# A routed FFN, attention and FFN block: table positions read four at a time, and a newly written order

## The chip, the cores and the metric

The kernel runs on one core of one Trainium2 chip. The metric is device time in microseconds (us) of one execution. The time before is the median of three runs, 914.29 us (911.71 to 915.51). One more execution was taken by the profiler: 918.61 us, with a span of 916.8 us from its first to its last instruction. All views of the trace are of that one execution.

## The reference, cut to what matters

`x` is 8 sequences of 512 tokens of 256 numbers, 4096 tokens in all. The block adds to it half of a routed feed-forward network (FFN), then sparse causal attention, then half of the same FFN again:

```python
x = x + 0.5 * _L0_ffn_ref(_layernorm(x), gate_w, w1, w2, w3)
x = x + _L0_attn_ref(_layernorm(x), W_q, W_k, gain, bias, log_mix, log_scale)
x = x + 0.5 * _L0_ffn_ref(_layernorm(x), gate_w, w1, w2, w3)

# the FFN: 8 experts, each token takes the two with the highest gate
weights, idx = top_k(softmax(xf @ gate_w.T), 2)       # the two weights sum to 1
x1 = silu(xf @ w1[e].T);  x3 = xf @ w3[e].T           # 256 -> 512
out = (x1 * x3) @ w2[e].T                             # 512 -> 256
result = sum over the token's two experts of weight * out

# the attention: each token sees the 8 earlier tokens that are most alike to it
A = the top 8 of x @ x.T below the diagonal
attn = softmax(where(A, q @ k.T / sqrt(32), -1e9))
delta = gelu((mix * x + (1 - mix) * attn @ x) * gain + bias) * scale
```

The reference computes all experts for all tokens and picks two. The kernel computes only those two.

## The kernel before

**Tiles.** Tokens are sorted by expert in DRAM. The normalized token, as 256 high and 256 low float16 numbers, is scattered by GpSimd (POOL) into a list of its expert in `hs`. A list is worked off in tiles of 128 rows. There are 71 tiles in each FFN, 142 in all, and tile `n` counts through both: 0 to 70 are the first FFN, 71 to 141 the second. Which expert and which row of `hs` a tile has is known only at run time. VectorE works it out into a table of 71 rows (`TAB`, one tile's expert and first row in each partition), step `table`. There are five tables, since tiles can start before all tokens are routed: the first FFN's tiles 0 to 8 use the first, 9 to 70 the second, and the second FFN has three, from tiles 71, 96 and 112 on.

**Steps of one tile**, with the engine, the line and the names that the trace shows:

- `load` (SyncE, SP): reads the tile's first row out of the table into a register (L914), then issues a transposing DMA of 128 rows of `hs` into `t_ht` (L921). It waits until tile n-3 has let go of its buffer.
- `which` (TensorE, PE): reads the tile's expert into a register (L1052).
- `up` (PE, L1061): twice 6 matmuls of 512 columns, into two PSUM banks.
- `tanh` (ScalarE, ACT, L1189), `gate` (VectorE, DVE, L1583), `high` (ACT, L1198), `glow` (DVE, L1589): silu, the product, and its split into two float16 parts `t_gp`. Where the buffer lies in the weights' tile, it is shown as `t_W`.
- `gt` (SP, L939): a transposing DMA of these parts into `t_gh` (or `t_W`). The first ones also wait until all weights are split.
- `down` (PE, L1073): 12 matmuls of 256 columns; `evict` (ACT, L1205); `store` (SP, L947): a DMA to `ys`.

A token's two results come back by `fetch` (POOL, L871: two indirect DMAs for each 128 tokens, 64 for an FFN) and `join` (DVE, L1598). Each fetch needs the stores of all tiles that can hold its tokens; in the second FFN the fetches of the first 24 of 32 token tiles need the store of tile 125.

**Ahead of the tiles** stand the norms, the routers (`rtop`, `rsel`, `rank`, `rpos`, then `scatter` on POOL, L850) and the splitting of the weights into two float16 parts in 24 pieces: `wh` on ACT (L1139) and `wl` on DVE (L1358). `scale` works out their scaling factors: `scale(1)` for the 16 pieces that `up` needs, `scale(2)` for the 8 that `down` needs. The nine `pads` (SP, L928 and L932) write zeros behind the lists; each but the first reads its place from `PADI` (L931). Tile 9 is the first that needs all pads and all scatters of the first FFN.

**The attention** works on the 8 sequences one after the other, each in 4 rows of 128 tokens, beside the tiles. Its transposes (`ht`, `pt`, `turn`) go through SP too.

**The order.** Nothing is scheduled at run time. `ORDER` is a text of 2900 letters; each is a kind of step (`KINDS`), and `Plan.run` takes the next step of that kind. Each engine then gets its own steps in that order and runs them strictly one after the other, with semaphore waits in between. So an instruction that waits holds up all that is behind it on its engine, and a DMA that is issued by SP waits behind all that SP has before it.

Of the kernel before, what the change touches and what calls it, by code (L numbers as in the profile page):

```python
# [1712 lines left out]
```

## Time and profile before

| | before |
|---|---|
| median of 3 runs | 914.29 us |
| the profiled execution | 918.61 us |
| its span | 916.8 us |
| mean granted TensorE clock | 0.929 of full speed |
| PE busy | 720.1 us (79%) |
| DVE busy | 579.0 us (63%) |
| ACT busy | 507.3 us (55%) |
| POOL busy | 349.6 us (38%) |

PE, DVE, ACT and POOL have busy times in the profile. SP computes nothing, so it has none; its instructions (`SPq`) are seen by line, with their durations, and in the chain of waits. That chain is the work that ended last, followed back from the last instruction: at each step to what released it, or to the instruction before it on its engine. "Idle before" is the time in which an engine stood still ahead of an instruction, with the name of what ended it.

### The profile page before, as it was taken

What the parts mean: (1) busy time and instruction counts of PE and PEld (TensorE: products, weight loads), DVE (VectorE), ACT (ScalarE), POOL (GpSimd) and SP (SyncE); (2) the same over time, 40 slices, a digit from 0 to 9 for tenths busy, and PEclk for the clock granted to TensorE, in tenths of its full rate; (3) what the DMA queues carried; (4) which work ended last, traced back from release to release, by engine and by line L of the source; (5) the groups of instructions that cost most, each with busy time, mean ns of one, the idle gap of its engine ahead of it and who ended that gap; (6) DMA issues with size and microseconds to landing.
All of it is one profiled execution on the core that took longest, in us unless ns stands there. A gap on an engine that the chain in (4) does not pass through costs nothing.

```text
span 916.8 us, 17617 instructions
## 1 busy us (share of the span) xinstructions
PE 720.1 (79%) x4672; PEld 431.0 (47%) x4672; DVE 579.0 (63%) x1652; ACT 507.3 (55%) x950; POOL 349.6 (38%) x378
## 2 busy tenths in 40 slices
PE   2732538988979898989788997889888698988961
PEld 2621214545446454555445554555555354544530
DVE  6769636632667787968778796896753323335754
ACT  5666523442448876869587876868623233332320
POOL 4578730000520536254544536160611000007774
PEclk9955769999999999999999999999999989999985
DMA  9942346555795689787797679886776556569997
GB/s 338 411 161 74 118 110 135 124 114 130 156 164 116 117 138 186 139 175 152 152 186 136 154 139 200 136 172 117 157 140 147 140 122 125 110 129 206 225 188 252
DMA packets 322088, 146.49 MB, mean 160 GB/s; under 512 B 289872, under 2 KB 310992, under 8 KB 321232
## 3 DMA queue, kind: packets, MB, share of 16 engines
q1 hardware_dynamic: 308848, 99.22, 53.0%
q0 software_dynamic: 13152, 46.15, 17.9%
q8 instruction: 48, 0.79, 0.4%
q14 instruction: 40, 0.33, 0.1%
HBM read 33.89 MB, written 41.94 MB: 83 GB/s over the span
## 4 chain that ended last, share of the span: by engine, by line
SPq 24%; PE 23%; DMA 14%; DVE 12%; POOL 10%; issue 10%; ACT 7%; POOLq 0%; ACTq 0%; DVEq 0%
PE B L1061 12%; SPq L921 7%; PE B L1073 6%; SPq L939 6%; SPq L914 4%; POOL t_hp L871 4%; POOL t_s L871 4%; DMA t_ph<-t_p 3%; SPq L947 3%; DVE t_W L1358 3%; DMA t_s<-ys,t_POSY 2%; POOL hs L850 2%; DMA t_ht<-hs 1%; DMA t_W<-t_W 1%; SPq L964 1%
## 5 line engine op out<-in xcount | busy, mean ns | idle before, releaser
L1061 PE MATMUL B<-t_W,t_ht 128*128 x1704 | 403.9, 387 | 56.9 <-DMA t_ht<-hs 27.2
L1061 PEld LDWEIGHTS B<-t_W,t_ht 128*128 128x128 f16 x1704 | 167.6, 99 | 244.3 <-issue 85.6
L1583 DVE SCALAR_TENSOR_TENSOR t_th<-B,t_K,t_th 128x512 f32<-128x512 f32 x142 | 106.2, 748 | 139.2 <-PE B L1061 93.6
L1073 PE MATMUL B<-t_W,t_gh 128*128 x1140 | 148.5, 282 | 30.5 <-DMA t_gh<-t_gp 22.4
L871 POOL DMA_INDIRECT t_hp<-ys,t_POSY x64 | 63.9, 998 | 256.6 <-DMA ys<-t_W 238.3
L850 POOL DMA_INDIRECT hs<-t_s,t_POS x112 | 116.6, 1041 | 84.4 <-DVE t_POS L1486 54.2
L1073 PEld LDWEIGHTS B<-t_W,t_gh 128*128 128x128 f16 x1140 | 110.9, 100 | 70.0 <-issue 44.3
L1189 ACT ACTIVATE t_th<-B,t_K 128x512 f32<-128x512 f32 x142 | 96.5, 682 | 74.6 <-PE B L1061 60.5
L1205 ACT ACTIVATE t_W<-B 128x256 f32<-128x256 f32 x142 | 53.2, 376 | 132.5 <-PE B L1073 90.1
L1198 ACT ACTIVATE t_gp<-t_th 128x512 f16<-128x512 f32 x95 | 59.4, 626 | 63.7 <-DVE t_th L1583 36.9
L1589 DVE TENSOR_TENSOR t_gp<-t_th,t_gp 128x512 f16<-128x512 f32 x95 | 66.9, 704 | 43.5 <-ACT t_gp L1198 43.1
L1073 PE MATMUL B<-t_W 128*128 x564 | 71.1, 277 | 9.5 <-DMA t_W<-t_W 8.1
L871 POOL DMA_INDIRECT t_s<-ys,t_POSY x64 | 64.0, 999 | 19.5 <-issue 19.2
L1073 PEld LDWEIGHTS B<-t_W 128*128 128x128 f16 x564 | 54.1, 99 | 27.6 <-issue 15.8
L837 POOL TENSOR_TENSOR t_ve<-t_ve,t_mhalf 128x4 f32<-128x4 f32 x24 | 26.3, 1096 | 104.2 <-DVE t_ve L1398 104.1
L1158 ACT ACTIVATE t_hp<-t_X,t_ve 128x256 f32<-128x256 f32 x96 | 49.6, 589 | 19.0 <-DVE t_ve L1404 18.9
L880 POOL TENSOR_TENSOR t_hp<-t_hp,t_W 128x256 f32<-128x256 f32 x32 | 26.3, 821 | 85.7 <-DVE t_hp L1661 85.6
L1198 ACT ACTIVATE t_W<-t_th 128x512 f16<-128x512 f32 x47 | 29.4, 626 | 31.4 <-DVE t_th L1583 17.9
L1589 DVE TENSOR_TENSOR t_W<-t_th,t_W 128x512 f16<-128x512 f32 x47 | 32.4, 688 | 20.4 <-ACT t_W L1198 20.3
L1598 DVE SCALAR_TENSOR_TENSOR t_X<-t_s,t_CW,t_X 128x256 f32<-128x256 f32 x64 | 30.7, 484 | 17.8 <-DMA t_s<-ys,t_POSY 16.5
L1125 PE MATMUL B<-t_s,t_ph 128*128 128x256 f16 x240 | 31.5, 273 | 10.6 <-DMA t_ph<-t_p 9.9
L1411 DVE TENSOR_TENSOR t_s<-t_hp,t_s 128x256 f16<-128x256 f32 x88 | 35.1, 450 | 4.4 <-ACT t_s L1168 4.4
(202 smaller groups left out, 901.1 us busy)
## 6 DMA issues: line engine op xcount, KB each, us to landing
ys<-t_W SPq DMA_DIRECT2D x142, 128.0 KB
t_W<-wk POOLq DMA_DIRECT2D x6, 2048.0 KB, 18.6
t_X<-x SPq DMA_DIRECT2D x8, 512.0 KB, 7.0
out<-t_X SPq DMA_DIRECT2D x7, 512.0 KB, 4.5
hs<-t_ph SPq DMA_DIRECT2D x18, 128.0 KB, 1.7
t_ht<-hs SPq DMA_TRANSPOSE x142
hs<-t_s,t_POS POOLq DMA_INDIRECT x112
t_gh<-t_gp SPq DMA_TRANSPOSE x95
```

The source lines that it names most:

```text
L850: eng.indirect_dma_start(hs_d[L], bass.IndirectOffsetOnAxis(ap=POS[:, k, t:t + 1], axis=0), S16[slot][:, j % 4, :], None).then_inc(d_sc[sl ...
L871: eng.indirect_dma_start(yg[:, k, :], None, ys_d[L][0:128 * last + 128, :], bass.IndirectOffsetOnAxis(ap=POSY[:, k, tile:tile + 1], axis=0 ...
L921: eng.dma_start(HT[n % 3][:].rearrange("p (a b) -> p a b", a=4), hs_d[L][bass.ds(row, 128), :], transpose=True).then_inc(d_in[n % 3], 16)
L939: eng.dma_start(GH[n % 3][:, :, :].rearrange("p a (b c) -> p (a b) c", c=128), GP[n % 3][:, :, :].rearrange("p a b -> p (a b)"), transpose ...
L1061: t = eng.matmul(B[b][:], HT[n % 3][:, (2 * hl + db) * 128:(2 * hl + db) * 128 + 128], W16[:, bass.ds(expert[n] * 4096 + (db * 2048 + wl * ...
L1073: t = eng.matmul(B[b][:, 0:256], GH[n % 3][:, gl, fb * 128:fb * 128 + 128], W16[:, bass.ds(expert[n] * 2048 + (W2OFF + wl * 1024 + fb * 25 ...
L1158: eng.activation(hp[:, j, :], X[:, t0 + j, :], ACT.Identity, bias=ve[:, 2, j:j + 1], scale=ve[:, 1, j:j + 1]).then_inc(s_hp, 1)
L1189: eng.activation(TH[n % 2][:], B[b][:], ACT.Silu, scale=K[:, 0:1]).then_inc(free[b], 1)
L1198: eng.activation(GP[n % 3][:, 0, :], TH[n % 2][:], ACT.Copy).then_inc(s_gh, 1)
L1205: eng.activation(YO[n % 3], B[b][:, 0:256], ACT.Copy).then_inc(free[b], 1)
L1583: eng.scalar_tensor_tensor(out=th[:], in0=B[b1][:], scalar=K[:, 7:8], in1=th[:], op0=ALU.mult, op1=ALU.mult).then_inc(free[b1], 1)
L1589: eng.tensor_tensor(gp[:, 1, :], th[:], gp[:, 0, :], ALU.subtract).then_inc(s_gl, 1)
```

## The change

It has three parts.

1. **The table's positions go through one row.** After each table a new step `line` on SP sends the column of first rows of those tiles that use this table to one partition (`LINE`), by a small DMA of its own. A new step `rows` reads up to four of them (two for the first tiles) with one instruction into four registers, ahead of the loads that use them. There are 38 such groups for the 142 tiles. `load` then only takes its register. The two instructions that checked the value's bounds are gone. On PE `which` still reads one value for each tile, without that check. The eight places in `PADI` are read together, ahead of the second pad; their check stays.
2. **`ORDER` is another text**, with the two new kinds in it (2943 steps, 5 `line` and 38 `rows` more).
3. `MO`, a tile of ones, now lies in a buffer that is used later, which only saves memory.

The core of the diff; of `ORDER` one line stands for all:

```diff
+    "))B))tB%fe))Bt%fezYYKLK($LtY%fe))YBt))$KLKLYB%Yt++$$qx%w+K+++fLepvK$YLD$K+fY!!!!++LK+e+$L$+-V+Y+qYxwu!!!++Kz"
...
+def tile_groups(seq):
+
+    groups = []
+    for n, (L, j) in enumerate(seq):
+        g = groups[-1] if groups else ()
+        if g and len(g) < (2 if n < 3 else 4) and seq[g[0]][0] == L and table_for(L, seq[g[0]][1]) == table_for(L, j):
+            g.append(n)
+        else:
+            groups.append([n])
+    return groups
...
+            P.streams.append(line(L, k))
...
                     n, = key
                     L, j = seq[n]
                     k = use["tab", n]
-                    tab = TAB[L][k]
-                    e.wait_ge(s_tab, nth("table", L, k))
-                    row = eng.value_load(tab[j:j + 1, 1:2], min_val=0, max_val=SPARE)
+                    row = first[n]
...
+                elif kind == "line":
+                    L, k = key
+                    e.wait_ge(s_tab, nth("table", L, k))
+                    j = listed[key]
+                    eng.dma_start(LINE[L][0:1, j[0]:j[-1] + 1], TAB[L][k][j[0]:j[-1] + 1, 1:2]
+                                  ).then_inc(d_line[L][k], 16)
+                elif kind == "rows":
+                    n, = key
+                    L, j = seq[n]
+                    k = use["tab", n]
+                    e.wait_ge(d_line[L][k], 16)
+                    _, regs = nc.values_load_multi_w_load_instructions(
+                        LINE[L][0:1, j:j + len(group[n])], engines=[mybir.EngineType.SP], min_val=0, max_val=SPARE,
+                        skip_runtime_bounds_check_because="the table's rows are cut off at the spare one")
+                    first.update(zip(group[n], regs))
...
-                        e.wait_ge(s_padi, L + 1)
-                        row = eng.value_load(PADI[0:1, i - 1:i], min_val=0, max_val=SPARE - 128)
-                        eng.dma_start(hs_d[L][bass.ds(row, 128), :], zrow).then_inc(d_pad, 16)
+                        if i == 1:
+                            e.wait_ge(s_padi, L + 1)
+                            _, ends = nc.values_load_multi_w_load_instructions(
+                                PADI[0:1, 0:8], engines=[mybir.EngineType.SP], min_val=0, max_val=SPARE - 128)
+                        eng.dma_start(hs_d[L][bass.ds(ends[i - 1], 128), :], zrow).then_inc(d_pad, 16)
...
-                    expert[n] = eng.value_load(TAB[L][k][j:j + 1, 0:1], min_val=0, max_val=7)
+                    expert[n] = nc.values_load(
+                        TAB[L][k][j:j + 1, 0:1], engines=[mybir.EngineType.PE], min_val=0, max_val=7,
+                        skip_runtime_bounds_check_because="the table counts the lists that end before a position")
```

What the change moves is seen in the order in which instructions stand on an engine. Line numbers differ: 921 before is 949 now (`load`), 939 is 984 (`gt`), 947 is 992 (`store`), 1358 is 1405 (`wl`), 1583 and 1589 are 1630 and 1636 (`gate`, `glow`).

**SP where the first tiles start.** The first `gt`, which waits until all weights are split (`s_wl`), and what is queued behind it. Before:

```order
L939 DMA_TRANSPOSE t_gh0<-t_gp0 128x8x128 [waits s_wl,s_gl]
L931 TENSOR_LOAD t_PADI
L931 ISA x2
L932 ISA
L932 DMA hs0<-t_ph0 128x512
L914 TENSOR_LOAD t_tab00
L914 ISA x2
L921 ISA [waits s_x3]
L921 DMA_TRANSPOSE t_ht1<-hs0 128x4x128
```

Now:

```order
L962 TENSOR_LOAD t_line0
L949 ISA [waits s_x3]
L949 DMA_TRANSPOSE t_ht0<-hs0 128x4x128
L949 ISA [waits s_x3]
L949 DMA_TRANSPOSE t_ht1<-hs0 128x4x128
L984 DMA_TRANSPOSE t_gh0<-t_gp0 128x8x128 [waits s_wl,s_gl]
L949 ISA [waits s_x3]
L949 DMA_TRANSPOSE t_ht2<-hs0 128x4x128
L984 DMA_TRANSPOSE t_gh1<-t_gp1 128x8x128 [waits s_gl]
```

The load of tile 4 (`t_ht1`) stood behind the first `gt` and stands ahead of it now; the pads went behind the first four `gt`.

**DVE where the weights are split.** `t_tab` is the table's result, L1358 (L1405 now) a piece `wl`, L1308 the begin of `scale(2)`, the others the first tiles' `gate` and `glow`. Before:

```order
L1541 CAST t_tab<-t_TR 71x1
L1543 SCALAR_TENSOR_TENSOR t_TR<-t_jio,t_TR 71x1
L1546 TENSOR_SCALAR t_tab<-t_TR 71x1
L1548 SCALAR_TENSOR_TENSOR t_TN<-t_TA,t_EB 128x64
L1358 SCALAR_TENSOR_TENSOR t_W<-t_W,t_SC 128x1024 x4
L1308 TENSOR_TENSOR t_p<-B,t_identf 128x128
```

Now:

```order
L1630 SCALAR_TENSOR_TENSOR t_th<-B,t_K,t_th 128x512
L1636 TENSOR_TENSOR t_gp<-t_th,t_gp 128x512
L1405 SCALAR_TENSOR_TENSOR t_W<-t_W,t_SC 128x1024 x2
L1636 TENSOR_TENSOR t_gp<-t_th,t_gp 128x512
L1405 SCALAR_TENSOR_TENSOR t_W<-t_W,t_SC 128x1024 x2
L1630 SCALAR_TENSOR_TENSOR t_th<-B,t_K,t_th 128x512
L1405 SCALAR_TENSOR_TENSOR t_W<-t_W,t_SC 128x1024 x2
L1630 SCALAR_TENSOR_TENSOR t_th<-B,t_K,t_th 128x512
L1636 TENSOR_TENSOR t_W<-t_th,t_W 128x512
L1556 TENSOR_SCALAR t_NTI<-B 128x8
```

The second table stood ahead of the last twelve pieces of the weights and begins (L1556) behind all of them now; `scale(2)` went from behind piece 15 to behind piece 3.

**SP in the second FFN**, tiles without attention beside them. Before:

```order
L914 TENSOR_LOAD t_tab12
L914 ISA x2
L921 ISA [waits s_x3]
L921 DMA_TRANSPOSE t_ht2<-hs1 128x4x128
L939 DMA_TRANSPOSE t_W<-t_W 128x8x128 [waits s_y,s_gl]
L914 TENSOR_LOAD t_tab12
L914 ISA x2
L921 ISA [waits s_x3]
L921 DMA_TRANSPOSE t_ht0<-hs1 128x4x128
```

Now:

```order
L962 TENSOR_LOAD t_line1
L992 DMA ys1<-t_W 128x256 [waits free4]
L984 DMA_TRANSPOSE t_gh0<-t_gp0 128x8x128 [waits s_y,s_gl]
L949 ISA [waits s_x3]
L949 DMA_TRANSPOSE t_ht1<-hs1 128x4x128
L992 DMA ys1<-t_W 128x256 [waits free5]
L984 DMA_TRANSPOSE t_gh1<-t_gp1 128x8x128 [waits s_y,s_gl]
L949 ISA [waits s_x3]
L949 DMA_TRANSPOSE t_ht2<-hs1 128x4x128
```

Each load had three instructions ahead of its own two; now one read stands ahead of four loads.

## Rows read from the trace of the kernel before

**Rows 1.** Stretches: us; busy of PE, PEld, DVE, ACT, POOL; PE clock; DMA share, GB/s.

```profile
153.60:262.40 108.80, 97.61 (x576) 55.69 (x576) 51.50 (x127) 45.61 (x85) 17.27 (x17) 0.98 0.69 139
262.40:680.60 418.20, 365.83 (x2383) 221.37 (x2383) 322.81 (x965) 310.39 (x601) 172.97 (x183) 0.98 0.76 150
680.60:825.20 144.60, 126.33 (x753) 72.21 (x751) 50.30 (x102) 48.11 (x93) 8.35 (x10) 0.98 0.61 129
```

**Rows 2.** The chain of waits in 153.6 to 825.2, shares by line.

```profile
by line: PE B L1061 13.8%; SPq L921 9.3%; issue 8.6%; SPq L939 7.9%; PE B L1073 7.8%; SPq L914 5.2%; DMA t_ph<-t_p 4.4%; SPq L947 3.6%; DMA t_W<-t_W 1.9%; SPq L964 1.8%; PE B L1086 1.8%; DMA t_ph<-t_s 1.7%; PE B L1100 1.6%; DMA t_ht<-hs 1.5
```

**Rows 3.** Waits of SP in 153.6 to 825.2: total us, times, longest.

```profile
SPq L939 <- DVE t_gp L1589: 25.8, 17, 4.4
...
SPq L57 <- DVE t_s L1411: 0.7, 1, 0.7
```

**Rows 4.** SP's instructions by line: ns min/median/max, first and last start.

```profile
L914 SPq TENSOR_LOAD <-t_tab x142: 265/466/1671, 35.8 to 867.7; - x142
L914 SPq FUSED_REGOPS  x142: 152/159/178, 36.3 to 868.4; - x142
L914 SPq SEQ_ASSERT  x142: 18/18/33, 36.6 to 868.6; - x142
...
L921 SPq DMA_TRANSPOSE t_ht<-hs x142: 1188/1202/2401, 55.4 to 868.7; - x142
...
L939 SPq DMA_TRANSPOSE t_gh<-t_gp x95: 1232/1260/4287, 121.7 to 882.7; - x95
...
L947 SPq DMA_DIRECT2D ys<-t_W x142: 319/572/1458, 143.7 to 897.5; - x142
...
L931 SPq TENSOR_LOAD <-t_PADI x16: 264/286/982, 100.5 to 737.0; - x16
...
L932 SPq DMA_DIRECT2D hs<-t_ph x16: 342/354/778, 101.2 to 737.8; - x16
```

**Rows 5.** Timeline of DVE at the start: start us, us, instruction, [idle before <-releaser].

```profile
50.46 0.16 DVE L1404 SCALAR_TENSOR_TENSOR t_ve<-t_mv,t_ve 128x4 f32<-128x4 f32 x1 [4.95 <-POOL t_ve L837]
...
62.08 0.17 DVE L1404 SCALAR_TENSOR_TENSOR t_ve<-t_mv,t_ve 128x4 f32<-128x4 f32 x1 [3.00 <-POOL t_ve L837]
...
89.41 0.28 DVE L1509 TENSOR_SCALAR t_NTI<-B 128x8 int32<-128x8 f32 x2
...
93.58 4.97 DVE L1358 SCALAR_TENSOR_TENSOR t_W<-t_W,t_SC 128x1024 f16<-128x1024 f32 x4
...
105.18 0.29 DVE L1310 TENSOR_REDUCE t_M<-B 128x1 f32<-128x128 f32 x1 [6.43 <-PE B L993]
...
119.14 2.46 DVE L1358 SCALAR_TENSOR_TENSOR t_W<-t_W,t_SC 128x1024 f16<-128x1024 f32 x2
```

**Rows 6.** Timeline of PE at the start.

```profile
98.80 6.28 PE L1061 MATMUL B<-t_W,t_ht 128*128 x18 [12.24 <-DVE t_W L1358]
...
128.20 6.94 PE L1061 MATMUL B<-t_W,t_ht 128*128 x18 [14.70 <-DMA t_ht<-hs]
134.98 1.47 PE L1073 MATMUL B<-t_W,t_gh 128*128 x12
...
153.56 2.76 PE L1061 MATMUL B<-t_W,t_ht 128*128 x12 [1.47 <-DMA t_ht<-hs]
```

**Rows 7.** Timeline of SP at the start: first `gt`, load of tile 4.

```profile
121.67 1.26 SPq L939 DMA_TRANSPOSE t_gh<-t_gp  x1
...
125.44 1.22 SPq L921 DMA_TRANSPOSE t_ht<-hs  x1
```

**Rows 8.** Timeline of POOL at the end: first and last of 64 gathers.

```profile
825.15 0.99 POOL L871 DMA_INDIRECT t_hp<-ys,t_POSY  x1 [132.79 <-DMA ys<-t_W]
...
907.54 0.95 POOL L871 DMA_INDIRECT t_s<-ys,t_POSY  x1 [0.31 <-issue]
```

**Rows 9.** DMA issues: small transfers, KB each, us from issue to landing.

```profile
t_W<-gain SPq DMA_DIRECT2D x1, 128.0 KB, 2.1
...
t_lg<-lg SPq DMA_DIRECT2D x1, 1.0 KB, 10.3
```

More of the change, by code:

```diff
@@ L242, in make_plan @@
     N = len(seq)
+    groups = tile_groups(seq)
+    head = {n: g[0] for g in groups for n in g}
     def of(name, leases):
@@ L441, in tile, with line, rows @@
         return Want(kind, key, after, **more)
+    def line(L, k):
+        yield Want("line", (L, k))
+    def rows():
+        for i, g in enumerate(groups):
+            L, j = seq[g[0]]
+            yield tile("rows", (g[0],), (("line", (L, table_for(L, j))),) + ((("load", (groups[i - 1][0],)),) if i else ()))
     def loads():
@@ L450, in loads @@
             after += (("pads", (L, 8)),) if KNOWN[L][k] == NT else ()
+            after += (("rows", (head[n],)),)
             yield tile("load", (n,), after + ((("up", (n - 3, 1)),) if n >= 3 else ()))
@@ L496, in make_plan @@
     P.run([prepare(), final(), first_routers(), tables(0), tables(1), sums(), scales(), split(), split2(),
-           scalars(), loads(), whiches(), ups(), downs(), tanhs(), gates(), highs(), glows(), turned(),
+           scalars(), rows(), loads(), whiches(), ups(), downs(), tanhs(), gates(), highs(), glows(), turned(),
            evicts(), stores()])
@@ L542, in macaron_kernel @@
         MD = sb("MD", [2, 2], F32)
-        MO = sb("MO", [2, 128], F32)
         MP = sb("MP", [128, 4], F32)
@@ L588, in macaron_kernel @@
         TAB = [[sb(f"tab{l}{k}", [NJ, 2], I32) for k in range(len(KNOWN[l]))] for l in range(2)]
+        LINE = [sb(f"line{l}", [1, NJ], I32) for l in range(2)]
+        listed = {key: [j for j in range(NJ) if table_for(key[0], j) == key[1]]
+                  for key in ((l, k) for l in range(2) for k in range(len(KNOWN[l])))}
+        group = {g[0]: g for g in tile_groups(seq)}
         S16.append(sb("hta", [128, 4, 512], F16))
@@ L592, in macaron_kernel @@
         QS, KS = QK
+        MO = QS[0:2, 0:256].bitcast(F32)
         SIMS = sb("sim", [128, 1024], F32)
@@ L623, in macaron_kernel @@
         d_o = sem("d_o")
+        d_line = [[sem(f"d_line{l}{k}") for k in range(len(KNOWN[l]))] for l in range(2)]
         s_const = sem("s_const")
@@ L899, in _ @@
             eng.dma_start(bias[:], bias_d).then_inc(d_bias, 16)
+            first = {}
             for kind, key in P.order:
```

55 lines of the change are left out of this document (27 added, 28 removed), and 14 rows, old and new, of the table KINDS.

## The prediction

> **What bounds the kernel now.** I read the busy times by stretch first, then the chain of waits, then SP's own instructions and waits, and last the timelines of the start and the end.
>
> The span falls into three parts. Up to 153.6 us the weights are prepared and the first nine tiles run; at 153.56 PE starts tile 9, the first that needs everything from the start [rows 6]. From 825.15 on POOL fetches the second FFN's results with 64 gathers, one directly after the other until 907.54, and the rest is the last one's landing, join and output [rows 8]. Between them lie 671.6 us with the other tiles and the attention.
>
> In this middle PE is busy for 97.6 + 365.8 + 126.3 = 589.7 us [rows 1], which is 87.8%, so 82 us are idle. Busy DVE is 77% and ACT 74% in the attention stretch (322.8 and 310.4 of 418.2), and DVE 47% and 35% in the two without it [rows 1]. What is full is SP: its eleven kinds of waits add up to 58.6 us in the middle, of which the first and the last are shown [rows 3], so it works or issues for 91% of it. The chain says the same: after the matmuls the largest names are SP's issues of loads, `gt` and stores, and the reading of one table value, L914, is 5.2% of it [rows 2]. That is 34.9 us of 671.6.
>
> **The reading of positions.** A load costs SP 0.466 + 0.159 + 0.018 = 0.643 us (medians) before its own DMA is issued [rows 4]; 142 of them are 91.3 us. Afterwards 38 reads are left and no check. What one read of four values takes isn't in this trace. Its lower bound is the shortest read of one value, 0.265 us (38 x 0.265 = 10.1 us left), its upper bound four medians, 1.864 us (70.8 us left) [rows 4]. I take the median of one read, 0.466, since it is one instruction as before: 17.7 us left, 19% of what it was. Of the chain's 34.9 us, then, 28.1 go (31.0 and 7.8 at the two ends). The rest of what SP saves, 91.3 - 17.7 - 28.1 = 45.5 us, lay beside PE's work and becomes waiting of SP for `glow`, its longest wait already [rows 3].
>
> The Trainium skill (Runtime: NRT & Kernel Launch, section Instruction fetch mechanics) speaks against the change: it says that loading registers costs about 200 ns for each register even in bulk. By that a group of four is 0.8 us, an estimate from that page, 30.4 us would be left, a third of the 91.3, and the gain would be 23.3 instead of 28.1. Reads of one value took 0.265 to 1.671 us here [rows 4]; no row of this trace shows a read of several.
>
> Against the saving speaks that the median read is 0.2 us longer than the shortest. If that excess is SP's DMA issues still draining, the next issue inherits it: 142 x 0.201 = 28.5 us of the 91.3 are then no gain. The sum keeps the medians; the range takes it in.
>
> PE's read in `which` loses its check too. I cost this at nothing: PE's sequencer does it while a tile's twelve or more matmuls run. Were that cover gone, PE would have stopped for it in each of 142 tiles, and the idle of the rows at the start has other names [rows 6].
>
> **The row.** Each of the five `line` DMAs adds one issue, about as long as a pad's 0.354 us [rows 4], and a landing between 2.1 us and 10.3 us, the small transfers of the trace; the longer one ran among the input's [rows 9]. The first has room: the table is read at 35.8, the first load goes at 55.4 [rows 4]. The others wait on SP for the table itself, and what is queued behind them waits too: tile 107's load and the `gt` of tile 103 at the last one. A big table takes 93.58 - 89.41 = 4.2 us on DVE [rows 5]. I take nothing, since SP has the loads of up to three tiles issued ahead, so PE has work; without that cover it is 4 x 4.2 = 17 us, kept for the range.
>
> **The start.** The last piece of the weights ended at 119.14 + 2.46 = 121.6 [rows 5], the first `gt` could go at 121.67, and the load of tile 4 stood behind it, so that PE stood still for 14.70 us until 128.20 [rows 6, 7]. DVE lost 4.95 and 3.00 us waiting for POOL's root ahead of a `shift` and 6.43 us in `scale(2)`, whose small matmul stood behind tiles 0 to 2 on PE [rows 5]. In the new order pieces of the weights stand ahead of those two `shift`, and `scale(2)` comes before all tiles. So 14.4 us of waiting go from the path to the last piece, and the table's 4.2 us now come after it. A new wait stands there: `gate` of tile 1 precedes piece 18, and needs both `up` of tile 1. At the start 18 matmuls took 6.28 us [rows 6], so two tiles take 8.4; I put DVE's wait at 3 us. The last piece ends at 121.6 - 14.4 - 4.2 + 3 = 106.0.
>
> From there SP sets tile 9. Behind the first `gt` and up to tile 9's load it has nine `gt` of 1.26 us (11.3), five loads of 1.20 (6.0), five stores of 0.57 (2.9), nine pads of 0.35 (3.2), the places of the pads with 0.29 + 8 x 0.177 = 1.7, and the `line`, one read and the bias gain's DMA with about 1.3 [rows 4]: 26.4 us. A load's issue to its matmul took 128.20 - 125.44 = 2.76 us, 1.2 of it counted [rows 6, 7]. That gives 134.0; for the wait on the second table and the gaps I add 4. PE has in the same time five tiles' `up` (13.8 us) and nine `down` of 1.47 (13.2) [rows 6], starting some 3 us after 106, so it comes to 136 by itself. Tile 9 starts at about **138** instead of 153.6: -15.6 us, between -20 and -8.
>
> Four `down` (5 to 8) more than before then lie ahead of tile 9: 4 x 1.47 = 5.9 us less in the middle.
>
> **The rest of the new order** moves some steps of every engine in the middle, for instance four tiles more ahead of the last router's `rank`, and five `down` in a row ahead of tile 112. I give this zero: the same work passes the same queues. It may be a gain, bounded by the 54 us that PE would still be idle, or a loss (below).
>
> **The end.** POOL's 64 gathers have the same order, each needs the one before it to be issued, and the first waits for the store of tile 125. The last store started at 897.5 [rows 4], ten us before the last gather, so what PE gains behind tile 125 is worth nothing. 91.6 us stay.
>
> **Sum.** 138 + (671.6 - 5.9 - 28.1) + 91.6 = 867.2 us span. The profiled execution was 1.8 us longer than its span, and 4.3 us longer than the median of the three runs. So 867.2 + 1.8 - 4.3 = **865 us**.
>
> **The rivals.**
> (a) *Registers are paid one by one*: four values take as long as four reads. For it: no row shows otherwise. Against: the two checks go in any case. The chain gives back 7.8 instead of 28.1 us: 885 us. The Trainium skill's rule on registers (the page and section above) leans this way without going as far.
> (b) *SP is freed and nothing comes of it in the middle*: SP waits for `glow`, and `glow` for DVE and ACT, which the chain shows only behind SP. For it: SP's longest wait is already for `glow`, 25.8 us [rows 3]. Against: 91% of SP is work. Only the start counts: 865 + 28.1 = 893 us.
> (c) *The attention stretch gets longer, and the kernel slower.* DVE, 77% busy there, runs in its written order. Where a tile's `gate` stands ahead of an attention row's `top` or `mask`, and PE's `msg` stands ahead of the next `up`, each waits for the other's turn. The new order puts about 18 us more of tiles between the first `qk` and the last `rank` (4.5 tiles' `up` and five `down`). PE's fill there was 365.8 / 418.2 = 87.5% [rows 1]; the forecast has 383.8 us of work in some 422. At 80% it would be 480, 58 us more: 923 us. It decides from 81% down, as 50 us of loss eat up the gain. For it: DVE and ACT are fullest there. Against: no stretch of the middle is below 87%.
> (d) *The order is worth more than zero*: half of the 54 us idle that is left goes: 838 us.
>
> **Chances.** Forecast 0.58 (848 to 884 by itself), (a) 0.10, (b) 0.14, (c) 0.10, (d) 0.08. A measurement of this kernel can tell about 0.5% from no change, 4.6 us. Faster by more than that is everything but (c) and the upper end of (b): 0.88. Within it 0.04, slower 0.08. The range leaves out (c), the lower half of (d) and the top of (b): 842 to 900.
>
> **What would show it.** In the changed kernel: one read for up to four loads, under 0.8 us, and SP waiting clearly more than 58.6 us in the middle (right), or reads of over 1.5 us (a). The last piece of the weights at about 106 and PE's tile 9 near 138. PE's fill between tile 9 and the first gather at 91% or more; with SP free and the fill still at 88% it is (b), with the stretch of the attention longer than 450 us (c). The first gather some 50 us earlier than 825, and 91 us from there to the end. Wrong would be the forecast above all if SP's freed time shows up as waiting for `glow` with PE as idle as before.

## The result, and the profile after

| | before | after |
|---|---|---|
| median of 10 runs each | 911.6 us (905.8 to 916.7) | 859.6 us (856.2 to 867.1) |
| ratio, 95% interval | | 0.943 (0.940 to 0.947) |
| span of the profiled execution | 916.8 us | 860.9 us |
| PE starts tile 9 | 153.6 us | 144.1 us |
| first gather of the end | 825.2 us | 769.7 us |
| tile 9 to first gather (the middle) | 671.6 us | 625.6 us |
| first gather to the end | 91.6 us | 91.2 us |

865 us were forecast. Of the 55.9 us that the span lost, 46.0 went in the middle and 9.5 in the start; forecast were 34.0 (28.1 and 5.9) and 15.6. The median lost 52.0: the profiled execution lay 7.0 us above its median before and 3.3 after, so a stretch that is compared between two single executions is good to some 4 us and not closer.

The lines have moved: what was L914 (the read) is L962, L921 (load) is L949, L939 (`gt`) is L984, L947 (store) is L992; `line` is L955. The middle by stretches, cut as in [rows 1] at PE's first `qk` and its last `rank` (us; busy of PE, PEld, DVE, ACT, POOL; PE clock; DMA share, GB/s):

```profile
144.10:237.60 93.50, 88.83 (x523) 50.30 (x524) 46.80 (x108) 44.31 (x82) 17.44 (x17) 1.00 0.71 147
237.60:658.50 420.90, 384.13 (x2499) 232.85 (x2498) 325.38 (x970) 314.35 (x609) 174.00 (x183) 0.98 0.79 155
658.50:769.70 111.20, 103.05 (x635) 61.47 (x634) 49.50 (x114) 40.78 (x79) 8.55 (x9) 0.98 0.70 146
```

PE was busy for 87.8% of the middle and is now for 576.0 / 625.6 = 92.1%; its idle time there went from 82 to 50 us. The chain of waits in the middle, by line:

```profile
by line: PE B L1108 21.0%; PE B L1120 12.7%; issue 7.3%; DMA t_gh<-t_gp 4.0%; DMA t_ph<-t_p 3.9%; SPq L949 3.5%; SPq L984 3.2%; DMA t_ht<-hs 2.9%; PE B L1172 2.6%; DVE t_th L1630 2.1%; SPq L992 1.9%; ACT L1236 1.7%; PE B L1133 1.6%; DMA t_W
```

Against [rows 2], SP's loads fell from 9.3% to 3.5%, `gt` from 7.9% to 3.2%, stores from 3.6% to 1.9%; the read had 5.2% and is no longer among the large names. `up` and `down` on PE rose from 21.6% to 33.7%. The waits of SP in the middle (total us, times, longest) answer to [rows 3]:

```profile
SPq L984 <- DVE t_gp L1636: 13.2, 15, 1.5
SPq L57 <- DVE t_p L1691: 13.2, 12, 2.6
SPq L949 <- PE B L1108: 12.8, 19, 2.4
...
SPq L955 <- DVE t_tab L1593: 7.2, 2, 4.9
...
SPq L1000 <- DVE t_s L1458: 0.7, 1, 0.7
```

The 13 kinds add up to 90.6 us, where 11 kinds had 58.6. They are spread: the longest kind has 13.2, where `glow` alone had 25.8. The new kind that `line` brings, SP waiting for the table, is 7.2 us in two waits. SP's instructions (ns min/median/max, first and last start), to set beside [rows 4]:

```profile
L962 SPq TENSOR_LOAD <-t_line x38: 308/1214/2057, 40.3 to 791.9; - x38
...
L949 SPq DMA_TRANSPOSE t_ht<-hs x142: 1188/1199/2582, 55.1 to 806.7; - x142
...
L984 SPq DMA_TRANSPOSE t_gh<-t_gp x95: 1231/1252/2477, 106.0 to 832.9; - x95
...
L992 SPq DMA_DIRECT2D ys<-t_W x142: 319/576/1734, 115.7 to 841.1; - x142
...
L955 SPq DMA_DIRECT2D t_line<-t_tab x5: 600/867/932, 33.9 to 665.9; - x5
```

A read for up to four loads takes 1.214 us at the median, not 0.466; that lies between the two signs that the prediction had named, under 0.8 and over 1.5. Added up one by one, the 142 reads before took 77.9 us and the 38 now take 44.4. The start, first DVE's last two weight pieces, then SP from the first `gt` to the load of tile 9, then PE (start us, us, instruction), against [rows 5 to 7]:

```profile
103.41 2.47 DVE L1405 SCALAR_TENSOR_TENSOR t_W<-t_W,t_SC 128x1024 f16<-128x1024 f32 x2
```

```profile
105.97 1.24 SPq L984 DMA_TRANSPOSE t_gh<-t_gp  x1
...
115.75 0.90 SPq L992 DMA_DIRECT2D ys<-t_W  x1
118.56 1.21 SPq L949 DMA_TRANSPOSE t_ht<-hs  x1
...
120.50 1.29 SPq L984 DMA_TRANSPOSE t_gh<-t_gp  x1
125.38 0.37 SPq L977 DMA_DIRECT2D hs<-t_ph  x1
...
141.31 1.20 SPq L949 DMA_TRANSPOSE t_ht<-hs  x1
```

```profile
110.23 2.74 PE L1120 MATMUL B<-t_W,t_gh 128*128 x12 [3.72 <-DMA t_gh<-t_gp]
...
129.73 2.19 PE L1120 MATMUL B<-t_W,t_gh 128*128 x12 [2.62 <-DMA t_gh<-t_gp]
...
142.16 1.50 PE L1120 MATMUL B<-t_W 128*128 x12 [2.23 <-DMA t_W<-t_W]
144.09 2.11 PE L1108 MATMUL B<-t_W,t_ht 128*128 x9 [0.44 <-DMA t_ht<-hs]
```

The last piece ended at 105.9, where 106.0 was forecast. Then SP needed 35.3 us to the issue of tile 9's load. Two holes in SP's DMAs are reading: 116.7 to 118.6 is mostly one group's read (1.74 us), and 121.8 to 125.4 the pads' eight places in one read of 1.27 us with their bounds checks. At the end POOL's gathers stand as in [rows 8]:

```profile
769.72 0.99 POOL L900 DMA_INDIRECT t_hp<-ys,t_POSY  x1 [99.27 <-DMA ys<-t_W]
```

### The profile page after: what moved, and what is told of

It reads as the page before. It is cut to its first block, busy times and chain, and to the rows that moved or that the text cites. A ratio compares the mean times of both kernels' runs of the same rounds, so it can differ in the third digit from the quotient of the medians.

```text
span 860.9 us, 16931 instructions
## 1 busy us (share of the span) xinstructions
PE 711.6 (83%) x4672; PEld 431.5 (50%) x4672; DVE 576.7 (67%) x1652; ACT 505.8 (59%) x948; POOL 353.2 (41%) x378
## 4 chain that ended last, share of the span: by engine, by line
PE 35%; DMA 15%; DVE 14%; SPq 10%; POOL 8%; ACT 8%; issue 8%; POOLq 0%; ACTq 0%; DVEq 0%
PE B L1108 19%; PE B L1120 11%; DMA t_gh<-t_gp 4%; POOL hs L879 3%; SPq L949 3%; DMA t_ph<-t_p 3%; SPq L984 3%; POOL t_hp L900 2%; DMA t_ht<-hs 2%; DVE t_th L1630 2%; POOL t_s L900 2%; PE B L1172 2%; DMA t_W<-t_W 2%; SPq L992 2%; DVE t_W L1405 1%
## 5 line engine op out<-in xcount | busy, mean ns | idle before, releaser
L1108 PE MATMUL B<-t_W,t_ht 128*128 x1704 | 399.9, 385 | 23.7 <-DVE t_th L1630 8.1
L1120 PE MATMUL B<-t_W,t_gh 128*128 x1140 | 146.6, 280 | 30.8 <-DMA t_gh<-t_gp 21.8
L879 POOL DMA_INDIRECT hs<-t_s,t_POS x112 | 120.1, 1072 | 75.4 <-DVE t_POS L1533 45.1
L1636 DVE TENSOR_TENSOR t_gp<-t_th,t_gp 128x512 f16<-128x512 f32 x95 | 66.1, 696 | 43.5 <-ACT t_gp L1245 43.1
L1645 DVE SCALAR_TENSOR_TENSOR t_X<-t_hp,t_CW,t_X 128x256 f32<-128x256 f32 x64 | 31.1, 492 | 16.2 <-DMA t_hp<-ys,t_POSY 15.0
```

Source lines behind the costliest of these rows:

```text
L879: eng.indirect_dma_start(hs_d[L], bass.IndirectOffsetOnAxis(ap=POS[:, k, t:t + 1], axis=0), S16[slot][:, j % 4, :], None).then_inc(d_sc[sl ...
L1108: t = eng.matmul(B[b][:], HT[n % 3][:, (2 * hl + db) * 128:(2 * hl + db) * 128 + 128], W16[:, bass.ds(expert[n] * 4096 + (db * 2048 + wl * ...
L1120: t = eng.matmul(B[b][:, 0:256], GH[n % 3][:, gl, fb * 128:fb * 128 + 128], W16[:, bass.ds(expert[n] * 2048 + (W2OFF + wl * 1024 + fb * 25 ...
L1636: eng.tensor_tensor(gp[:, 1, :], th[:], gp[:, 0, :], ALU.subtract).then_inc(s_gl, 1)
L1645: xs.on(eng.scalar_tensor_tensor(out=X[:, tile, :], in0=yg[:, k, :], scalar=CW[:, k, tile:tile + 1], in1=X[:, tile, :], op0=ALU.mult, op1= ...
```

## The experiments

The theory behind the forecast, **SP**: SP's issuing and reading set the middle, and the reading taken from it is the gain. Its rivals: **order**, the steps moved on all engines bring the gain and SP's reading lay beside them; and **both**, each half needs the other. A table of all runs, whose ratios are to the kernel before on the same chip. "Not waiting" is the middle minus the sum of SP's waits in it, so gaps between its instructions count as work; PE busy is that of the middle. The medians and ratios come from several executions, the four columns behind them from one each.

| run | median us | ratio (95%) | tile 9 at | middle | SP not waiting | PE busy |
|---|---|---|---|---|---|---|
| before | 911.6 | 1 | 153.6 | 671.6 | 613.0 | 589.8 |
| order_only | 907.6 | 0.994 (0.991 to 0.996) | 148.0 | 663.3 | 614.9 | 587.8 |
| before_no_check | 890.0 | 0.976 (0.972 to 0.981) | 152.3 | 646.9 | 578.4 | 585.0 |
| rows_checked | 880.5 | 0.965 (0.960 to 0.971) | 147.5 | 639.3 | 556.0 | 578.7 |
| ones | 871.1 | 0.953 (0.948 to 0.958) | 143.9 | 635.0 | 551.2 | 581.7 |
| read_only | 870.7 | 0.953 (0.949 to 0.957) | 150.0 | 628.1 | 535.5 | 582.7 |
| the changed kernel | 859.6 | 0.943 (0.940 to 0.947) | 144.1 | 625.6 | 535.0 | 576.0 |
| which_checked | 862.1 | 0.945 (0.938 to 0.952) | 146.3 | 622.4 | 530.4 | 577.9 |
| eights | 863.3 | 0.951 (0.946 to 0.956) | 147.2 | 621.4 | 517.2 | 577.3 |
| pads_unchecked | 856.9 | 0.940 (0.937 to 0.943) | 143.1 | 626.3 | 524.4 | 579.3 |
| pads_act | 858.1 | 0.941 (0.936 to 0.947) | 142.8 | 621.7 | 512.8 | 579.0 |
| store_act | 856.1 | 0.944 (0.936 to 0.951) | 144.3 | 617.5 | 472.8 | 573.7 |
| store_act_ends | 854.7 | 0.940 (0.933 to 0.948) | 142.2 | 619.6 | 502.5 | 571.6 |
| both_act | 859.7 | 0.943 (0.939 to 0.946) | 144.8 | 623.8 | 492.7 | 577.9 |

### The two halves

`order_only` is the kernel before with the changed kernel's order:

```diff
 ORDER = (
-    "&&&B&&sB#&Bs#sxedXX%edXKLK&!XL!KL&&B#&sKLBs!)!p)#vuo)ededXK))tyyL#XKeLd!D)))yyyyyX!KLX*KXLK!!XpLK<)vur1))&&)"
+    the order of the changed kernel without line and rows
...
```

> The changed written order with the old reading: SP and PE read one value for each tile, with its check, as before; no `line`, no `rows`. Theory SP (SP's occupied time sets the middle, and the gain there is the reading that was taken from SP): 142 reads and checks are back on SP, so only the start and the four `down` ahead of tile 9 are left, about 6 and 6 us of the 52, and the time is 900 us (893 to 906). Theory order (the steps moved on all engines bring it, and SP's reading lay beside them): 865 us, within 10 us of the changed kernel. Theory both (the new order was worked out for short reads and needs them): nearly nothing is left, 905 to 915.

`read_only` is the changed kernel with the order of the kernel before, into which `line` and `rows` are put:

```diff
 ORDER = (
-    "))B))tB%fe))Bt%fezYYKLK($LtY%fe))YBt))$KLKLYB%Yt++$$qx%w+K+++fLepvK$YLD$K+fY!!!!++LK+e+$L$+-V+Y+qYxwu!!!++Kz"
+    the order of the kernel before, line behind its table, rows some steps ahead of its first load
...
```

> The old written order with the new reading: every `line` as far behind its table, and every `rows` as many of SP's steps ahead of its first load, as in the changed kernel where the old order has room for it; PE's read without its check. Theory SP: the middle's 40 us come back nearly whole, the start's 9.5 do not: 872 us (862 to 882). Theory order: the old order waits where it waited, 903 us (895 to 912). Theory both: each half alone brings less than its share, 885 to 900, and the two gains together fall clearly short of 52.

The order alone brought 0.6%, 5.8 us by the medians. The two profiled executions lie 13.7 us apart (tile 9 5.6 us earlier, the middle 8.3 shorter), as the one before is 7.0 above its median and this one 2.5 below its own. So how the 5.8 us divide can't be told; the start alone would account for them. The reading alone brought 4.7%: 43.5 us in the middle and 3.6 in the start. 0.994 x 0.953 is 0.947, and 0.943 (0.940 to 0.947) was measured: the two halves add up. The first run alone lay where **both** had it (905 to 915), but the second is 14 us under that theory's range, so it falls, and **order** with it. **SP** expected 900 and 872 and got 907.6, just above its range (893 to 906), and 870.7.

### What of the reading it was

> The kernel before with one thing taken away: the bounds check of the position that SP reads for each load (142 x 0.177 = 25 us of SP); every value is still read by itself from the table, the order is the old one, PE's check stays. Theory SP at the rate that the check showed in the changed kernel (21 of 25 us): 891 us (886 to 896), 0.977 of the kernel before. At the rate of the chain of the kernel before (34.9 of 91.3): 902 us, 0.99. Theory together (the check only costs where the new order has made SP the bound): 911, 1.0.

```diff
-                    row = eng.value_load(tab[j:j + 1, 1:2], min_val=0, max_val=SPARE)
+                    row = nc.values_load(
+                        tab[j:j + 1, 1:2], engines=[mybir.EngineType.SP], min_val=0, max_val=SPARE,
+                        skip_runtime_bounds_check_because="the table's rows are cut off at the spare one")
```

> The changed kernel with the bounds of every value checked on SP behind its read, as before: 142 checks of two instructions, 0.159 + 0.018 us. Theory SP: 25 us more of SP, 0.38 of it on the path: 869 us (864 to 876). Theory order: 860, hidden in SP's waits for `up` and `glow`.

```diff
-                        LINE[L][0:1, j:j + len(group[n])], engines=[mybir.EngineType.SP], min_val=0, max_val=SPARE,
-                        skip_runtime_bounds_check_because="the table's rows are cut off at the spare one")
+                        LINE[L][0:1, j:j + len(group[n])], engines=[mybir.EngineType.SP], min_val=0, max_val=SPARE)
```

The bounds check alone is worth 2.4% in the old order and costs 0.965 - 0.943 = 2.2% in the new one, some 20 us each: about two fifths of the whole gain, for two instructions of 0.15 and 0.018 us. In the old order that is what **SP** expected at this rate (891, measured 890.0); in the new one 880.5 lay above both expectations (869 and 860). The two stand in the trace of `rows_checked` (instructions by line) like this:

```profile
L962 SPq FUSED_REGOPS  x142: 147/152/187, 41.8 to 809.0; - x142
L962 SPq SEQ_ASSERT  x142: 18/18/32, 42.0 to 809.2; - x142
L962 SPq TENSOR_LOAD <-t_line x38: 308/1222/2122, 41.0 to 808.2; - x38
```

142 x 0.170 = 24.1 us of SP, so each microsecond of SP's checks cost the kernel 0.8, not the 0.38 that the chain's share had given. In `before_no_check` SP's time without waits fell by 34.6 us, more than the 25.1 of the rows; the rest fell between instructions and in DMA issues, and the middle got 24.7 shorter.

> The changed kernel with groups of one: 142 reads of one value from the row, each behind the load before it, in place of 38; no checks. The price of the number of reads by itself. Theory SP: 104 more reads of 0.47 us (the median of one value in the kernel before) are 49 us of SP, of which 0.38 lie on the path as in the kernel before (34.9 of 91.3): 18 us, 878 us (870 to 890). If the registers were paid one by one, SP's time for reading would be the same as with groups of four, 38 x 1.21 = 46 us, and the time 860. Theory order: 860 too, but with SP's waits shorter by some 50 us.

```diff
-        if g and len(g) < (2 if n < 3 else 4) and seq[g[0]][0] == L and table_for(L, seq[g[0]][1]) == table_for(L, j):
+        if g and len(g) < 1 and seq[g[0]][0] == L and table_for(L, seq[g[0]][1]) == table_for(L, j):
...
```

`ORDER` has a `rows` ahead of each load in it, 142 instead of 38, and is otherwise the same.

> The changed kernel with groups of up to eight: 20 reads in place of 38. Theory draining (a read is long because it waits for SP's DMA issues ahead of it to drain, not for its values): one of eight takes about 1.3 us, the reading 26 us instead of 44, and of the 18 saved 0.44 to 0.84 count: 845 to 852 us. Theory registers (the values are paid one by one, some 0.25 us each on top of 0.2, as 0.45 for one and 1.2 for four would have it): 2.2 us a read, 44 us as before, 860 us (856 to 864).

```diff
-        if g and len(g) < (2 if n < 3 else 4) and seq[g[0]][0] == L and table_for(L, seq[g[0]][1]) == table_for(L, j):
+        if g and len(g) < (2 if n < 3 else 8) and seq[g[0]][0] == L and table_for(L, seq[g[0]][1]) == table_for(L, j):
...
```

Here 20 `rows` are left in `ORDER`.

The reads of `ones`, by line:

```profile
L963 SPq TENSOR_LOAD <-t_line x142: 262/450/1203, 40.4 to 816.9; - x142
```

and those of `eights`:

```profile
L962 SPq TENSOR_LOAD <-t_line x20: 372/2049/3046, 41.0 to 777.7; - x20
```

One value takes 0.450, a group of up to four 1.214, one of up to eight 2.049 us: each value more costs (2.049 - 1.214) / 4 = 0.21 us, and from one to four 0.25. Some groups are smaller; the 33 that hold four values and the 15 that hold eight have medians of 1.261 and 2.349, which is 0.27 us for each value more, both times. Added up one by one, the reads take 72.8 us in `ones`, 44.4 in the changed kernel and 38.7 in `eights`. So grouping by four saves 28.4 us of SP and was worth 0.953 - 0.943 = 1.0%, 9 us, which puts `ones` at 871.1, between its two expectations (878 and 860); grouping by eight saves 5.7 more of SP and brought nothing (0.951, 0.946 to 0.956, if anything slower). The draining of DMA issues falls as the sole reason for long reads: at the median, registers are paid one by one. But that is no fixed price, as the shortest read of four values took 0.308 us, hardly more than the shortest of one, 0.262. What stands in front matters: sorted by the instruction ahead, the ten reads of four behind a `gt` took 1.28 to 2.00 us, seven of them 1.56 or 1.57, while three between 480 and 575 us took 0.31 to 0.43. Why those are short is open.

`ones` lies 4.1% under `order_only`, 2.2% of it the check. The other 1.9% hold three things that were not parted: the source (a row instead of a column of the table), the pads' eight places in one read, and PE's check. The last was tried:

> The changed kernel with PE's own read of the expert checked as before, 142 checks of 0.151 + 0.018 us on PE's sequencer; SP as changed. Groups of one cost 11.5 us and yet are 37 us below the old reading in the same order, and SP's checks alone were 21 of that: 16 us are open, and PE's check is one of the things that went. Theory cover (the sequencer checks while a tile's matmuls run, as the prediction has it): 860 us (856 to 864). Theory PE (the check holds up PE's queue): 142 x 0.169 = 24 us at most, 872 to 884.

```diff
-                    expert[n] = nc.values_load(
-                        TAB[L][k][j:j + 1, 0:1], engines=[mybir.EngineType.PE], min_val=0, max_val=7,
-                        skip_runtime_bounds_check_because="the table counts the lists that end before a position")
+                    expert[n] = eng.value_load(TAB[L][k][j:j + 1, 0:1], min_val=0, max_val=7)
```

862.1 us, 0.945 (0.938 to 0.952): no difference can be seen, and 872 and more is excluded. That fits the matmuls covering the check. The source and the pads' read stay unparted.

### The start

> The changed kernel without the bounds checks of the pads' places, eight values, which SP does in one piece at 122 to 125 us, ahead of the load of tile 9, and once more in the second half. Theory SP (the start's last stretch is SP's issuing, as the prediction has it): tile 9 goes 1.3 to 1.5 us earlier, at 142.7, and the kernel takes 2 to 3 us less, 857. Theory loop (from 115 us on every tile waits for its own up, tanh, gate, high, glow, gt and down in turn): tile 9 stays at 144 us within 0.5, and the time at 860.

```diff
-                                PADI[0:1, 0:8], engines=[mybir.EngineType.SP], min_val=0, max_val=SPARE - 128)
+                                PADI[0:1, 0:8], engines=[mybir.EngineType.SP], min_val=0, max_val=SPARE - 128,
+                                skip_runtime_bounds_check_because="the counts bound the ends")
```

> The changed kernel with the pads, nine DMAs and the checked read of their eight places, issued by ACT instead of SP, 7.2 us of SP's work between 119.8 us and the load of tile 9 (nine DMAs 3.9, the read 1.3, its checks 2.0), and as much again ahead of tile 107. Theory SP (SP works without a gap from the first `gt` to the load of tile 9, and so sets the start): tile 9 goes at 137 to 139 instead of 144, and the kernel takes 6 to 10 us less, 852 (848 to 855). Theory loop (each tile's up, tanh, gate, high, glow, gt and down follow one another, and SP waits within them): tile 9 at 143 to 145, 860. Theory ACT (the pads stand in ACT's queue ahead of the highs that the loop needs): tile 9 later than 145.

```diff
         @block.sync
...
-                elif kind == "pads":
...
         @block.scalar
...
+                elif kind == "pads":
...
-                                PADI[0:1, 0:8], engines=[mybir.EngineType.SP], min_val=0, max_val=SPARE - 128)
+                                PADI[0:1, 0:8], engines=[mybir.EngineType.Activation], min_val=0, max_val=SPARE - 128)
```

Without the pads' check tile 9 came 1.0 us earlier, between the two expectations and nearer to **SP**. But in `which_checked`, where SP has the same work as in the changed kernel, tile 9 came 2.2 us later, so 1.0 decides nothing, and the times of the two kernels can't be told apart. With the pads on ACT, tile 9 came at 142.8, which looks like the **loop**, but its trace says more. SP's timeline there, and its wait in 106 to 143 us:

```profile
105.23 1.24 SPq L972 DMA_TRANSPOSE t_gh<-t_gp  x1
...
132.15 1.81 SPq L972 DMA_TRANSPOSE t_W<-t_W  x1
140.09 1.20 SPq L949 DMA_TRANSPOSE t_ht<-hs  x1
```

```profile
SPq L57 <- DMA hs<-t_ph: 5.8, 1, 5.8
```

and PE's:

```profile
138.15 1.50 PE L1108 MATMUL B<-t_W 128*128 x12 [0.68 <-ACT t_W L1252]
142.81 4.46 PE L1096 MATMUL B<-t_W,t_ht 128*128 x13 [3.16 <-DMA t_ht<-hs]
```

SP was through with the `gt` at 134.0 instead of 140.0, and PE's `down` of tile 8 went at 138.15 instead of 142.16. Counted from the first `gt`, that is 32.9 us instead of 36.2; `both_act`, with the pads on ACT too, has 32.9 as well, and `which_checked` 37.0. Then SP stood for 5.8 us, since the load of tile 9 needs the last pad, and the last pads now stood in ACT's queue behind its evictions. So SP did hold up the tiles of the start, by 3.3 us at tile 8, and none of the three theories had the third thing, the pads' own place. A version with the pads early and off SP was not tried.

### Is SP still the bound?

> The changed kernel with all 142 `store` issued by ACT instead of SP, at the same places of the written order: SP has 67 us less to issue in the middle (0.57 each), ACT so much more. It asks whether SP is still what bounds the changed kernel. Theory SP still: of a saved microsecond of SP 0.44 (reads) to 0.84 (checks) came off the time; 67 us would be 30 to 56, but PE is idle for only 49 us of the middle, so I expect 835 us (825 to 848). Theory SP no longer (its 82 us of waits in the middle say that it is idle enough): 860 (855 to 865). Theory ACT (80 us more on ACT, which is 75% busy in the attention): that stretch gets longer, 865 to 885.

```diff
         @block.sync
...
-                elif kind == "store":
...
         @block.scalar
...
+                elif kind == "store":
+                    n, = key
+                    L, j = seq[n]
+                    b, turn, _ = use["y", n]
+                    e.wait_ge(free[b], turn + 1)
+                    eng.dma_start(ys_d[L][128 * j:128 * j + 128, :], YO[n % 3]).then_inc(d_y[n % 3], 16)
```

> As the run before, but the 64 stores of tiles 26 to 89, which lie in the attention, stay on SP: only the 78 in the stretches without it go to ACT, which is a third busy there. Theory SP still: half of the saving, 847 us (840 to 853); if ACT is what the attention waits for, this one is faster than the run with all stores moved. Theory SP no longer: 860.

```diff
+                elif kind == "store" and not 26 <= key[0] <= 89:
...
-                elif kind == "store":
+                elif kind == "store" and 26 <= key[0] <= 89:
```

> The three small reliefs of SP together: the stores of the stretches without attention and the pads on ACT, and no bounds check for the pads' places. By the ratios of the three runs alone (0.9403, 0.9413 and 0.9401 against 0.9433) added up: 0.9351, 852 us (848 to 855), clearly under the changed kernel. Theory SP no longer (once the reading is cut, the middle goes by PE's work and by short waits spread over all engines): 0.938 to 0.943, 855 to 860, no better than each alone. If it came to 845 or less, SP would still have been the bound.

```diff
...
-                elif kind == "pads":
...
+                elif kind == "pads":
...
+                                PADI[0:1, 0:8], engines=[mybir.EngineType.Activation], min_val=0, max_val=SPARE - 128,
+                                skip_runtime_bounds_check_because="the counts bound the ends")
...
+                elif kind == "store" and not 26 <= key[0] <= 89:
...
-                elif kind == "store":
+                elif kind == "store" and 26 <= key[0] <= 89:
```

The ratios of all three, 0.944, 0.940 and 0.943, can't be told from the changed kernel's, and all three times lie at or near what **SP no longer** expected. In `store_act` SP's time without waits fell by another 62 us, and the wait of its loads for PE, 12.8 us in the changed kernel, is now the longest in the middle:

```profile
SPq L949 <- PE B L1102: 44.3, 37, 3.9
SPq L57 <- DVE t_p L1691: 26.3, 19, 3.0
SPq L984 <- DVE t_gp L1636: 22.1, 21, 2.8
```

ACT issues a store in less time than SP did (0.576 at the median). In the attention, where ACT is busiest, `store_act_ends` left the stores on SP and was no faster that can be told, so nothing shows that ACT took the gain:

```profile
L1245 ACTq DMA_DIRECT2D ys<-t_W x142: 326/327/1397, 114.5 to 838.5; - x142
```

The middle took 617.5 us with PE busy for 573.7 of them, 92.9%:

```profile
144.30:761.80 617.50, 573.68 (x3647) 342.83 (x3645) 420.38 (x1188) 400.17 (x769) 199.80 (x210) 0.99 0.78 154
```

Its 43.8 us of idle PE have many names; the two largest are these:

```profile
PE B L1127 <- DMA t_hta<-t_s: 8.0, 2, 7.7
PE B L1114 <- ACT t_W L1252: 7.4, 12, 1.3
```

Step by step, each microsecond taken from SP was worth less than the one before: 24.7 / 34.6 = 0.71 (before to `before_no_check`), 18.8 / 42.9 = 0.44 (on to `read_only`), 8.1 / 62.2 = 0.13 (the changed kernel to `store_act`). Even these 8.1 us may be scatter: `which_checked`, with the same work on SP as the changed kernel, has a middle 3.2 us shorter, and `both_act`, with 42.3 us less of SP, one 1.8 shorter. Added to the changed kernel, SP's work costs at once (`rows_checked`); taken from it, nothing comes. The change has brought SP to the point where relieving it brings nothing more that can be told. That PE's own work, 572 to 590 us in all these runs, now sets the middle is likely from its fill, but no run took work from PE, so it isn't shown. No version beat the changed kernel by more than can be told.

## Why the prediction came out as it did

**SP bounds the middle, and reading is part of it: right.** The halves show it: with the old order kept, the reading alone brought 43.5 us in the middle. That SP's time is the cause, and not only what goes with it, is shown by the check put back and taken away by itself.

**What one read of four takes: wrong, and too low by a factor of 2.6.** The term was 0.466 us, since it is one instruction; 1.214 was measured, 46.1 us left for 38 reads instead of 17.7. It lay inside the bounds (0.265 to 1.864), and rival (a), registers paid one by one, was nearer, though four cost 2.7 times as much as one and not four times. The Trainium skill (Runtime: NRT & Kernel Launch, section Instruction fetch mechanics) has about 200 ns for each register even in bulk, of loads that the runtime puts in. The medians here are a little above that for each value more, 0.21 to 0.27 us, and a whole read of four is 1.21 against the 0.8 estimated from that page; the shortest read of four, 0.308, is far below it. The mistake was to weigh a row on one value as if it spoke of four.

**How much of the saving lies on the path: wrong, and too low.** The chain's share of the middle (28.1 of 73.6 us, 0.38) was taken as the gain. But the chain counts only the reads that it runs through; a read or a check off it still sets back every issue behind it on SP. The check by itself showed 0.8 of its rows' time in either order. The two errors have opposite signs: by the medians less was saved than forecast (66.2 + 25.1 - 46.1 = 45.2 instead of 73.6 us), and the middle still gave 40.1 us beyond the four `down` instead of 28.1. (Medians leave out the long reads: added up, 77.9 + 25.1 - 44.4 = 58.6 us were saved, of 103.0 and not 91.3.) The total is near the forecast because errors cancel, which is luck. In the middle reads that were priced too low stand against a share that was too low, and in sum it gave 12.0 us more than forecast; the start gave 6.1 us less.

**Checks and reads as one price: not parted.** The sum had them as 0.643 us together. Some 20 of the 52 us are the check, about 9 the grouping by four.

**PE's `which` without its check, nothing: right** (`which_checked`). **The row's DMA, nothing: not contradicted.** SP waited 7.2 us in the middle for the table ahead of `line`, with waits of 90.6 us in all; PE's waits there don't name it. It wasn't tried by itself.

**The start: the last piece came when forecast (105.9 against 106.0), partly by luck, and from there on it was wrong.** The wait in `scale(2)` fell from 6.43 to 0.39 us as forecast. But DVE still waited 4.9 us in three waits for POOL's root, where none was left in the forecast, and 1.5 us in two for `up`, where 3 was put; the larger ones are shown:

```profile
51.09 0.16 DVE L1451 SCALAR_TENSOR_TENSOR t_ve<-t_mv,t_ve 128x4 f32<-128x4 f32 x1 [1.95 <-POOL t_ve L866]
53.08 0.29 DVE L1357 TENSOR_REDUCE t_M<-B 128x1 f32<-128x128 f32 x1 [0.39 <-PE B L1038]
...
64.33 0.16 DVE L1451 SCALAR_TENSOR_TENSOR t_ve<-t_mv,t_ve 128x4 f32<-128x4 f32 x1 [2.03 <-POOL t_ve L866]
...
96.11 0.75 DVE L1630 SCALAR_TENSOR_TENSOR t_th<-B,t_K,t_th 128x512 f32<-128x512 f32 x1 [0.95 <-PE B L1108]
```

DVE's idle time up to the last piece fell by 10.9 us (30.5 to 19.6) where 14.4 - 3 = 11.4 were forecast, as smaller waits made up the rest. Tile 9 came at 144.1 instead of 138, 9.5 us earlier instead of 15.6. SP's work from the first `gt` to the issue of that load was the term of 26.4 us (25.2 without the load itself) with 4 for gaps, 29.2; it took 35.3: the read of four was 1.74 instead of 0.47 us, and the pads' places took 3.6 (a read of 1.27, eight checks and the gaps) instead of 1.7; the other 2.9 us are not split. That SP holds up this stretch is shown by the 3.3 us that tile 8 gained in `pads_act`; that the load also needs the last pad was overlooked.

**Four `down` more, -5.9, and the rest of the order zero: not contradicted, and not shown.** At equal reading the middle with the new order was 8.3 us shorter (`order_only`) and 2.5 us shorter (the changed kernel against `read_only`), 5.4 on the mean, each between two single executions. By the medians the whole order was worth 5.8 us alone and 9 on top of the reading, and tile 9's earlier start takes 5.6 to 5.9 of that. So 15.6 + 5.9 = 21.5 us for the start and the four `down` were too much, also with the 3.6 us that the reading alone gave the start.

**The end: right**, 91.2 us against 91.6.

**The rivals.** (a) didn't come as a time (885 us), though its read was nearer. (b), SP freed and nothing won, didn't come at this step, but nothing that can be told was won at the next, `store_act`. (c) didn't come: the attention stretch took 420.9 us with PE busy for 91.3% of it, where 383.8 us of work in some 422 had been forecast and 384.1 were measured. (d) didn't come: PE is idle for 50 us in the middle, not for the 27 of that rival.

## What to carry to other kernels

Look at the engine that issues DMAs as at any other: add up its waits, and when they are few, price each of its instructions in full, also the two that only test a value's bounds, rather than by its share in the chain of waits. Don't take a read of several values for the price of one: here it cost 0.27 us for each value more at the median, so grouping saved the fixed part alone, and groups of more than four brought nothing. After each step ask again whether that engine is still the bound: here, with PE 92% busy, SP's next 62 us were worth nothing that can be told.

## What the runs showed that was not expected

A bounds check of 0.17 us for each of 142 values, on a queue that computes nothing, was worth more than grouping the reads: 2.2 to 2.4% against 1.0%.

PE's busy time in the middle fell with its idle time, from 589.8 to 576.0 us, where the four `down` explain 5.9; it fell in `before_no_check` too (585.0), with the same work in the same order. The granted clock of the first stretch is 1.00 after and 0.98 before. What of it is the clock and what is matmuls that stand waiting while counted as busy was not settled.
